# The second expert layer run in three phases of tiles, in one block with the RWKV layer

### What is the reference?

```python
# RWKV mixer, 1024 channels, per batch: a running sum over the tokens
e = exp(clip(W + K, -20, 10)); eu = exp(clip(U + K, -20, 10))
A = shift(cumsum(e * V)) + eu * V;  B = shift(cumsum(e)) + eu
x = layernorm(x + (sigmoid(R) * A / B) @ Wo.T + bo)

# second expert layer: 8 experts, the best 2 of each token
top_logits, top_idx = top_k(x @ gate_w, 2)
w_dense = einsum('tk,tke->te', softmax(top_logits), one_hot(top_idx, 8))
for e in range(8):
    xe = x + dom[e]
    h = silu(xe @ W1[e]) * (xe @ W3[e])          # 128 -> 512
    out = out + w_dense[:, e:e + 1] * (h @ W2[e])  # 512 -> 128
x = layernorm(x + out)
```

### Which lines change?

The second expert layer's tiles are moved into the block of the RWKV layer, and its loops are written out. They run in three phases: 9 tiles that batches 0 and 1 fill for certain, 8 more that three batches fill, and the other 22, 39 in all. Each phase has its own table; the first two take full tiles only, and a count of tiles used is carried on. The steps that finish batches 2 and 3 (the last outputs, norms, choice of experts, slots, scatters) are put between the first tiles of each engine's stream. The weights of the two experts travel as a column of the sorted row, and each tile's result is multiplied as it leaves PSUM, so that the end only adds. Some steps of the RWKV loop move by one tile. The diff, cut to its core:

```diff
-TILES = B * S * 2 // P + E8
+TILES = (B * S * 2 + E8 * (P - 1)) // P
+SOONER = (2, 3)
+PHASE_FROM = [0] + [-(-(b * S * 2 - E8 * (P - 1)) // P) for b in SOONER]
+PHASE_TO = PHASE_FROM[1:] + [TILES]
+PHASES = len(PHASE_TO)
+MOST = max(hi - lo for lo, hi in zip(PHASE_FROM, PHASE_TO))
...
-XW = D + 1
+XW = D + 2
...
-            CHOOSE_AT, LOGITS_AT, COUNTS_AT, WEIGH_AT, SLOTS_AT, SCATTER_AT = 18, 19, 20, 20, 20, 21
+            CHOOSE_AT, LOGITS_AT, COUNTS_AT, WEIGH_AT, SLOTS_AT, SCATTER_AT = 18, 18, 20, 20, 19, 20
+            BLANK_AT = 14
+            TABLE_AT = CT * (SOONER[0] - 1) + SLOTS_AT + 1
+            BEFORE_TABLE = (*SOONER, B)
...
-                sp.wait_ge(pad_ready, 1)
-                for e in range(E8):
-                    row = sp.value_load(pad_row[0:1, e:e + 1], min_val=0, max_val=SORTED - P)
-                    sp.dma_start(x_sorted[bass.ds(row, P), :], a["blank_rows"][e * P:(e + 1) * P, :]).then_inc(cleared, 16)
+                def blank_ends():
+                    sp.wait_ge(pad_ready, 1)
+                    for e in range(E8):
+                        row = sp.value_load(pad_row[0:1, e:e + 1], min_val=0, max_val=SORTED - P)
+                        sp.dma_start(x_sorted[bass.ds(row, P), :], a["blank_rows"][e * P:(e + 1) * P, :]).then_inc(cleared, 16)
+
+                def rows_sorted(g):
+                    sp.wait_ge(table_ready, g + 1)
+                    sp.wait_ge(scattered, BEFORE_TABLE[g] * 2 * TB * 16)
+                    if g == PHASES - 1:
+                        sp.wait_ge(cleared, (1 + E8) * 16)
+
+                def load_weights(t):
+                    w = t % RING
+                    e = sp.value_load(owner[0:1, t:t + 1], min_val=0, max_val=E8 - 1)
+                    if t >= RING:
+                        sp.wait_ge(h3_ready[4], t - RING + 1)
+                    sp.dma_start(w_now[w][:, :], a["w13_1"][bass.ds(e, 1)].rearrange("o d h -> d (o h)"))\
+                        .then_inc(w_loaded[w], 16)
+
+                def load_rows(t):
+                    w = t % RING
+                    row = sp.value_load(first_row[0:1, t:t + 1], min_val=0, max_val=SORTED - P)
+                    if t >= RING:
+                        sp.wait_ge(y_done, t - RING + 1)
+                    sp.dma_start(x_in[w][:, :], x_sorted[bass.ds(row, P), :]).then_inc(x_loaded[w], 16)
+
...
+                sp.wait_ge(owner_ready, 1)
+                for t in range(RING):
+                    load_weights(t)
+                rows_sorted(0)
+                for t in range(RING):
+                    load_rows(t)
+                for t in range(RING, TILES):
+                    if t == BLANK_AT:
+                        blank_ends()
+                    if t in PHASE_FROM:
+                        g = PHASE_FROM.index(t)
+                        sp.wait_ge(owner_ready, g + 1)
+                        rows_sorted(g)
+                    load_rows(t)
+                    load_weights(t)
+                all_stored(TILES)
+                sp.wait_ge(y_ready, NTILE)
+                sp.wait_ge(put_done, NTILE)
...
-                for b in range(B - 1):
-                    for i in range(2 * TB):
-                        if b * CT + SCATTER_AT + i // 2 >= NTILE:
-                            scatter(b, i)
-                norm_on_pool(pool, 3, B - 1)
                 for i in range(2 * TB):
-                    scatter(B - 1, i)
+                    if CT + SCATTER_AT + i // 2 >= NTILE:
+                        scatter(1, i)
+
+                def store(t):
...
+                for t in range(TILES):
+                    store(t)
+                    if 1 <= t <= 2:
+                        for i in range(TB):
+                            scatter(B - 2, TB * (t - 1) + i)
+                    if t == 3:
+                        norm_on_pool(pool, 3, B - 1)
+                    if 7 <= t < 7 + TB:
+                        for i in range(2):
+                            scatter(B - 1, 2 * (t - 7) + i)
+                for b in range(B):
+                    root(b)
...
+                def turn_in(t):
+                    w = t % RING
+                    pe.wait_ge(x_loaded[w], (t // RING + 1) * 16)
+                    pe.wait_ge(xe_ready, t)
+                    pe.transpose(turned_in[:, 0:P], x_in[w][:, 0:D], ident[:, :]).then_inc(xt_full, 1)
...
+                def go_down(t):
+                    e = pe.value_load(owner[0:1, t:t + 1], min_val=0, max_val=E8 - 1)
+                    pe.wait_ge(hid_ready[4], t + 1)
+                    pe.wait_ge(y_done, t)
...
                 output(NTILE - CT)
                 output(NTILE - CT + 1)
-                turn_norm(b)
-                logits(b)
-                output(NTILE - CT + 2)
-                output(NTILE - CT + 3)
-                counts(b)
-                for n in range(NTILE - HALF, NTILE):
-                    output(n)
-                turn_norm(B - 1)
-                logits(B - 1)
-                counts(B - 1)
+                pe.wait_ge(ld_ffn1, E8 * 16)
+                pe.wait_ge(owner_ready, 1)
+                pe.wait_ge(sum_ev_ready, NTILE)
+                pe.wait_ge(th_ready, NTILE)
+                turn_in(0)
+                turn_norm(B - 2)
+                up(0)
+                turn_in(1)
+                for t in range(1, TILES):
+                    up(t)
+                    if t + 1 < TILES:
+                        turn_in(t + 1)
+                    if t - 1 in PHASE_FROM[1:]:
+                        pe.wait_ge(owner_ready, PHASE_FROM.index(t - 1) + 1)
+                    go_down(t - 1)
+                    if t == 1:
+                        logits(B - 2)
+                    if t == 2:
+                        counts(B - 2)
+                    if t <= 3:
+                        output(NTILE - CT + 2 * t)
+                        output(NTILE - CT + 2 * t + 1)
+                    if t == 5:
+                        turn_norm(B - 1)
+                    if t == 6:
+                        logits(B - 1)
+                    if t == 7:
+                        counts(B - 1)
+                go_down(TILES - 1)
...
+                for t in range(TILES):
+                    silu(t)
+                    if t == 0:
+                        keep_now(B - 2)
+                    if t == 1:
+                        copy_rows(B - 2)
+                        weigh(B - 2)
+                    if t == 5:
+                        keep_now(B - 1)
+                    if t == 6:
+                        copy_rows(B - 1)
+                        weigh(B - 1)
...
-                        nc.vector.tensor_scalar(gate[:, k, b * TB:(b + 1) * TB], tg[:, :], sign, 0.5, ALU.mult, ALU.add)\
+                        nc.vector.tensor_scalar(x_row[k][:, :, D + 1], tg[:, :], sign, 0.5, ALU.mult, ALU.add)\
...
+                def make_table(g):
+
+                    lo, n = PHASE_FROM[g], PHASE_TO[g] - PHASE_FROM[g]
+                    ours, last = slice(lo, lo + n), g == PHASES - 1
+                    steps = Steps(dve, route_step, table_from(g), TABLE_STEPS + (0 if last else TAKE_STEPS))
+                    did, settle = steps.did, steps.settle
+                    settle()
+                    if last:
+                        nc.vector.tensor_copy(pad_row[:, :], start[0:1, 0, :]).then_inc(pad_ready, 1)
+                    did(nc.vector.tensor_tensor(cnt[:, 0:E8], start[0:1, 0, :], region[0:1, 0:E8], ALU.subtract))
+                    settle()
+                    did(nc.vector.tensor_tensor(over[:, :, :], cnt[:, :].unsqueeze(2).to_broadcast([1, E8 + 1, NT]),
+                                                thr[0:1, int(last), :].unsqueeze(1).to_broadcast([1, E8 + 1, NT]), ALU.is_gt))
+                    settle()
+                    did(nc.vector.tensor_reduce(tiles[:, :], over[:, :, :], mybir.AxisListType.X, ALU.add))
+                    settle()
+                    did(nc.vector.tensor_tensor(left[:, :], tiles[:, :], used[:, :], ALU.subtract))
+                    settle()
+                    did(nc.vector.tensor_tensor_scan(tiles_to[:, 1:], one_row[0:1, 0:E8 + 1], left[:, :], 0.0, ALU.mult, ALU.add))
+                    settle()
+
+                    did(nc.vector.tensor_tensor(later[:, 0:n, :], tiles_to[:, 1:E8 + 1].unsqueeze(1).to_broadcast([1, n, E8]),
+                                                tile_no[0:1, ours].unsqueeze(2).to_broadcast([1, n, E8]), ALU.is_le))
+                    did(nc.vector.tensor_tensor(gone[:, :], tiles[:, :], tiles_to[:, 1:], ALU.subtract))
+                    settle()
+                    nc.vector.tensor_reduce(owner_f[:, 0:n], later[:, 0:n, :], mybir.AxisListType.X, ALU.add)\
+                        .then_inc(owner_found, 1)
+
+                    did(nc.vector.scalar_tensor_tensor(base[:, :], gone[:, :], float(P), region[0:1, :], ALU.mult, ALU.add))
+                    settle()
+                    did(nc.vector.tensor_tensor(skip[:, :], base[:, 1:], base[:, 0:E8], ALU.subtract))
```

(236 more changed lines are left out.)

192 lines of the change are left out of this document (14 added, 178 removed).

### What does the profiler show before the change?

One profiled execution on the slowest core, in us unless ns is written; L12 is line 12 of the kernel. 1 busy time (PEld: TensorE's weight loads), 2 busy tenths in 40 slices (PEclk: granted clock), 3 DMA queues, 4 the chain that ended last, 5 costly groups with the idle time before them and its releaser, 6 DMA issues. The chain is left out here.

```text
span 668.9 us, 10067 instructions
## 1 busy us (share of the span) xinstructions
PE 481.5 (72%) x2851; PEld 311.1 (47%) x2861; DVE 447.0 (67%) x1154; ACT 280.4 (42%) x359; POOL 217.2 (32%) x203
## 2 busy tenths in 40 slices
PE   6788778884859984868776867773720699999920
PEld 3333434342435553323342433432720699999910
DVE  2757787674586653699999999999450244444448
ACT  2677776672311222666676665562210122222200
POOL 1620020102171111344443448448433033333321
PEclk9869999798779997899989989986555799999975
DMA  5697443000500001400000000000004577777552
GB/s 191 177 234 186 113 121 87 1 1 0 205 0 0 1 1 39 124 1 0 0 1 0 1 4 20 9 3 26 25 21 127 161 230 233 233 233 234 161 138 63
DMA packets 38728, 57.05 MB, mean 85 GB/s; under 512 B 6780, under 2 KB 27260, under 8 KB 38676
## 3 DMA queue, kind: packets, MB, share of 16 engines
q1 hardware_dynamic: 36388, 51.87, 26.9%
q0 software_dynamic: 2304, 4.74, 2.1%
HBM read 46.09 MB, written 11.56 MB: 86 GB/s over the span
## 5 line engine op out<-in xcount | busy, mean ns | idle before, releaser
L1576 PE MATMUL sc<-xe,w_now 128*128 128x128 f32 x640 | 80.8, 280 | 1.1 <-DVE xe L1627 1.1
L1576 PEld LDWEIGHTS sc<-xe,w_now 128*128 128x128 f32 x640 | 76.2, 195 | 2.0 <-DVE xe L1627 1.8
L1627 DVE TENSOR_SCALAR xe<-tail,dom 128x128 f32<-128x128 f32 x40 | 14.0, 351 | 86.6 <-PE tail L1566 86.6
L1549 POOL DMA_INDIRECT y_rows<-y_out,place x40 | 38.2, 956 | 94.4 <-DVE y_out L1646 94.1
L279 POOL TENSOR_TENSOR rstd<-var_e,m_half 128x4 f32<-128x4 f32 x12 | 13.7, 1138 | 169.9 <-DVE var_e L261 169.9
L1050 POOL TENSOR_TENSOR num<-sum_ev,prods 128x512 f32<-128x512 f32 x32 | 40.6, 1269 | 80.6 <-issue 30.5
L1610 ACT ACTIVATE sil<-sc 128x512 f32<-128x512 f32 x40 | 23.9, 597 | 99.1 <-PE sc L1576 99.1
L1134 PE MATMUL tail<-lent,num 128*128 128x128 f32 x256 | 42.6, 323 | 25.1 <-DVE num L1311 17.0
L1134 PEld LDWEIGHTS tail<-lent,num 128*128 128x128 f32 x256 | 38.5, 230 | 34.0 <-DVE num L1311 23.0
L474 PE MATMUL sc<-q_st,k_st 72*128 72x512 bf16 (+3 forms) x256 | 48.4, 324 | 5.7 <-DMA k_st<-k_split 4.6
L1121 PE MATMUL sc<-mix_v,lent 128*128 128x512 f32 x64 | 36.5, 653 | 13.4 <-DVE prods L1293 12.8
(11 more groups left out here) (228 smaller groups left out, 1004.9 us busy)
## 6 DMA issues: line engine op xcount, KB each, us to landing
w_now<-in_w SPq DMA_DIRECT2D x40, 512.0 KB, 4.3
k_st<-k_split SPq DMA_DIRECT2D x32, 96.0 KB
x_in<-x_sorted SPq DMA_DIRECT2D x40, 64.5 KB, 2.9
q_st<-q_split SPq DMA_DIRECT2D x16, 144.0 KB
w_all<-in_w SPq DMA_DIRECT2D x8, 256.0 KB, 5.3
y_got<-y_rows SPq DMA_DIRECT2D x8, 256.0 KB, 5.1
q_split<-part SPq DMA_DIRECT2D x4, 384.0 KB, 4.2
k_split<-part SPq DMA_DIRECT2D x4, 384.0 KB, 5.0
```

The lines of the kernel that those rows point to most:

```text
L1549: nc.gpsimd.indirect_dma_start(out=y_rows[:, :], out_offset=bass.IndirectOffsetOnAxis(ap=place[w][:, 0:1], axis=0), in_=y_out[w][:, :], in ...
L1576: ins = pe.matmul(to[:, f * P:(f + 1) * P], w_now[j][:, lo + f * P:lo + (f + 1) * P], xe[w][:, :], start=True, stop=True)
```

### How long did it take before?

| What | Value |
|---|---|
| time, median of 3 runs | 669.66 us (667.57 to 670.19) |
| profiled execution, its own time | 670.72 us |
| span in its trace | 668.9 us |
| busy: TensorE, VectorE, ScalarE, GpSimd | 481.5, 447.0, 280.4, 217.2 us |
| weights of a tile, issue to landing (median of 40, 512 KB) | 4.3 us |
| rows of a tile, issue to landing (median of 40, 64.5 KB) | 2.9 us |
| operations of the one table on VectorE | 498.38 to 501.87 us |

### What was predicted before the run?

TensorE was taken to pace the expert tiles. Gains of 54 us (start 48 sooner, one tile fewer 2.8, shorter end 3) against costs of about 12, 7, 4, 7 and 1 us were said to leave 24: 646 us, from 630 to 663.

### What happened to the run time?

Change in run time: -2.4%.

The changed kernel takes 654.51 us (median; 653.62 to 655.71) against 669.92 us: a ratio of 0.9764, 95% interval 0.9739 to 0.9788. It is 15.4 us faster, where the forecast of 646 us meant 24. The profiled execution took 655.06 us, its span is 653.2 us.

A forecast was written before the change was run, and what follows sets the result against it.

The forecast's parts named there:

- The gain: Start of the expert tiles: first tile at 474 us, 48 us sooner, run while batches 2 and 3 drain.
- The first table: VectorE ahead of the last sums: some ten small operations on a full engine, about 4.5 us.
- The shorter end: Combination after the last tile: 4 of 8 groups of four narrow operations become wide, some 3 us less.
- The price of the drain: Among the first tiles: TensorE drain work about 12 us, GpSimd stall about 7, small waits, tables and half clock about 7.
- Its TensorE work: The drain's own TensorE work, once in the gap and now between tiles: about 12 us lost.
- the wait for GpSimd: GpSimd issues eight scatters and two stores before batch 3's norm, so VectorE stalls in the fourth tile: about 7 us.
- small waits: Small waits, tables and half clock together: about 7 us lost.
- Late rows: Rows and weights asked for only after a tile's result is read: 1 us likeliest, tiles may take 2.9 to 3.1 us.
- Blank rows: Eight blank-row issues, 10.03 us of the queue, inside the tile loop with at most three tiles loaded ahead: about 4 us.

### Why the range held, and where the sum was off

The forecast was 646 us, from 630 to 663; measured were 654.5 us. The side was right, and the waits that the forecast named are in the traces; two terms of its sum were too small.

- **The gain.** The forecast put the first tile at 474 us instead of 522.51, while batches 2 and 3 still drain; it came at 472.05 us. The two traces show the gain there: TensorE busy 19.20 us instead of 7.79 from 480 to 500 us. The first table took VectorE 3.3 us (445.17 to 448.44 us), forecast 4.5. The shorter end, forecast 3 us, gave 3.3 us.
- **The price of the drain.** Its TensorE work, the wait for GpSimd and small waits were put at 12 + 7 + 7 = 26 us. Tiles 0 to 13 (counted from 0) took 60.7 us from transpose to transpose, 24.4 above full pace, which is 2.79 us a tile. Add 2.9 us at the last tile, and take off 3.8 us by which the 40 tiles of the kernel before, too, took longer than 40 times 2.79 us. That is 23.5 us, a little less; it bears out the total and not its three parts. GpSimd's row of issues is part of it: VectorE waited 5.76 us for the norm, TensorE 4.74 us for VectorE, and the next 16 tile matmuls took 3.62 us instead of 1.95. With the norm put ahead of four scatters the kernel took 650.9 us, 3.6 us less.
- **Late rows: the step that failed.** The forecast saw that rows, and the weights behind them, are asked for only when the result of four tiles back has been read, called only the weights close to too late, and counted 1 us, though it named 2.9 to 3.1 us a tile as possible. From tile 20 to 38 alone it cost 5.4 us (3.09 us a tile against 2.79). There, by the issue times in the traces, the weights were asked for 4.3 us (median) before their first matmul, where the kernel before had 9.0 us, and they took 4.2 us to land; the rows were asked for 4.0 us before their transpose instead of 9.4. With the weights asked for ahead of the rows these tiles took 2.94 us, so late weights are about half of the loss; all of it went only when the rows no longer waited for the result (2.79 us).
- **Blank rows: the second.** The eight issues, 9.69 us of SyncE's queue, were to cost 4 us "with at most three tiles loaded ahead". Tiles 13 to 20 took 31.5 us, 11.9 above full pace. With rows tied to the result only one tile beyond the current one is asked for when the issues begin. With three ahead 4 us would have been about right: with the rows untied, 3.2 us are left, though part of the issues then fell beside a tile of the drain that took 6.8 us. The forecast had both facts and did not join them. With the eight issues moved to ScalarE, and the rows still tied, the wait of 7.6 us behind them is gone and tiles 13 to 20 took 22.2 us.

These two terms make 17.3 us where 5 were counted, 12.3 us too little. The earlier start (50.5 us instead of 48), the lighter drain (23.5 instead of 26) and the shorter end (3.3 instead of 3) give back 5.3 us. The terms as written leave a gain of 22.8 us (53.8 less 31), not the 24 that the forecast states; less 12.3 and plus 5.3 that is 15.8 us, against 15.7 us between the two traces. That the time missed the forecast by only 8.5 us, inside a range 33 us wide, is in part luck: errors of both signs met.

The main cause of the outcome, then: running the first tiles in the drain starts the tile stage 50.5 us sooner, and that stage grows by 38.1 us. The largest part of that growth that one wait explains, shown by undoing it alone, is the tie of the next rows to the read result: with the weight column copied out with the place, so that rows are asked for as early as before the change, the kernel took 641.5 us, 13.0 us less, and the late tiles ran at 2.79 us again. With the blank rows off SyncE as well, and the norm sooner, it took 635.7 us.

The Trainium skill, "DMA: Bandwidth & Descriptors", section "Anatomy of one DMA — SWDGE (gpsimd) path", says that DMA engines do not wait on semaphores and that any wait happens on the issuing sequencer before dispatch. The section describes DMAs that GpSimd issues; here SyncE issues the loads, and the trace agrees: SyncE stood 52.2 us in 32 waits for results in front of row issues, and the weights, whose own buffer the kernel frees earlier, stood behind them. Asked for ahead of the rows, they were issued 6.8 us before their matmuls instead of 4.3.

What stays open: with all three changes (rows untied, blank rows on ScalarE, norm sooner) tiles 0 to 13 still take 20.6 us above full pace, which no run splits into the drain's matmuls, table operations and slow clock. Nor does a run show why the last 18 tiles took 57.8 us instead of 55.6 with only the blank rows moved to ScalarE.

### What carries over to other kernels?

When a load ring's buffer gets a late reader, here a weight column read with the result, the ring loses depth for every load behind it in the same queue; copy the small late thing out and free the buffer early. Count how many tiles are truly in flight at the worst moment, from the semaphore that frees the buffer and not from the ring's size, before putting a block of other issues into that queue. When phases overlap, list for each in-order engine what its next urgent instruction stands behind.

### What was not expected of the hardware?

- A transfer whose address comes from a register is dear for the queue to issue: eight blank rows took 9.69 us of SyncE, 1.2 us each, though one DMA instruction shows 0.34 us; in the same queue, loads from fixed addresses follow each other every 0.47 us (262.25, 262.73 and 263.20 us). Each blank-row issue has a register load of its address ahead of it; that this takes the rest is likely, but no run took it away. On ScalarE, two behind each Silu, they did not stretch the tiles there (tiles 10 to 13 took 12.36 us, against 12.35 with the issues on SyncE).
- A stop costs more than its own time. Behind 7.63 us without work TensorE made 8 matmuls in 2.07 us (1.06 usual) and the next 16 in 2.65 us (1.95), 1.7 us more in all; the granted clock was 1.00 from 530 to 540 us, 0.66 on average from 540 to 550 us, and 1.00 again from 550 to 560 us.
- The rows of a tile, 65 KB, landed in 1.7 to 5.4 us with a median of 2.3 us. The one tile from tile 20 on for which the trace names a wait for rows (0.72 us at 610.62 us) had them asked for 5.45 us earlier, at 605.17 us: there the spread and not the median was too long for the lead.
